# Attention in a decoder kernel: scores made twice, row sums by a ones matrix on TensorE

### What is the reference?

```python
scores = jnp.einsum('bhsd,bhtd->bhst', q, k) / jnp.sqrt(DEPTH)   # 256 x 256 per head
scores = scores + mask          # window of 64 (first), key mask (second), none (third)
attn = jax.nn.softmax(scores, axis=-1)
out = jnp.einsum('bhst,bhtd->bhsd', attn, v)
x = x + out.transpose(0, 2, 1, 3).reshape(b, s, 256) @ Wo + bo
...
```

### What was edited?

For each head the scores are made as before but without the mask, on banks 0 and 1, ten slots ahead; VectorE takes the row maxima (with a mask: two `tensor_tensor_reduce` that add the mask and take the maximum). Per four heads the negated maxima are split in two bf16 parts, turned by two small matmuls, copied by ScalarE to `shift_rows`, and stored by a DMA as two more rows of the stacked queries; the stacked keys have ones there. Then the scores are made again with the keys on partitions (98 contracted rows, mask added by a matmul), and one exponential per head writes the probabilities where the value matmul reads them. The row sums come from a second set of matmuls, with `which` (ones and zeros) in the place of the values. The four transposes of a head, the copies of its probabilities and the turning of the inverted sums go. VectorE inverts 128 x 256 sums per half batch. ScalarE takes over the first two key parts and query parts, and the values' copy; the bias of the values is folded into the output bias once. Each store of the stack is cut in two (heads 0 to 7, heads 8 to 15). The batch loop is unrolled.

```diff
-            def scores(b, i, par):
-                wait_past(pe, s_ex, at(b, RSTEP, TJ * users(i), base * RSTEP))
-                if mask is not None:
-                    nc.tensor.matmul(sbank[:, 0:TJ * cols], identb[:], mask..., start=True, stop=False, ...)
+            def scores(g, i):
+                if i % 8 == 0:
+                    pe.wait_ge(s_stk[i // 8], NSTACK * (g + 1))
+                wait_past(pe, s_mx, H * g + i - 1)
                 for j in range(TJ):
...
+            def scores_across(g, i):
+                if i % 4 == 0:
+                    pe.wait_ge(s_shd, 16 * (HEADS * g + i // 4 + 1))
+                wait_past(pe, s_ex, H * g + i - 1)
+                to = bank[2 + i % 2]
+                if maskT is not None:
+                    nc.tensor.matmul(to[:, 0:TJ * cols], identb[:], maskT..., start=True, stop=False, ...)
+                for k in range(TJ):
+                    last = nc.tensor.matmul(to[:, k * cols:(k + 1) * cols], kS[0:SHIFTED, g % 2, head_of(i), k * P:(k + 1) * P],
+                                            qS[0:SHIFTED, g % 2, head_of(i), span(cols, k)], start=maskT is None, stop=True, ...)
...
-            def transpose_probs(b, g):
-                for k in range(TJ):
-                    for j in range(TJ):
-                        last = nc.tensor.transpose(bank[2 + g % 2][...], probs[:, g % 4, j, k * P:(k + 1) * P], ident[:])
...
             def attend(g, r):
                 for k in range(TJ):
                     for c in range(4):
+                        nc.tensor.matmul(bank[4 + f][32 * c:32 * c + 32, span(cols, k)], va[...], probsT[...], ...)
+                for k in range(TJ):
+                    for c in range(4):
+                        last = nc.tensor.matmul(bank[4 + f][32 * c:32 * c + 32, lo:lo + cols], which[:, HD * s:HD * s + 32], probsT[...], ...)
...
+            def normalise_heads(g, f):
+                nc.vector.reciprocal(inverse[:], bank[4 + f][:, S:2 * S]).then_inc(s_rc, 1)
+                nc.vector.tensor_tensor(oT[:, g % 2, f, :], inverse[:], bank[4 + f][:, 0:S], ALU.mult).then_inc(s_on, 1)
...
+            def exponentials(g, i):
+                act.wait_ge(s_s2, H * g + i + 1)
+                wait_past(act, s_pv, HEADS * g + i // 4 - 1)
+                nc.scalar.activation(to, frm, ACT.Exp).then_inc(s_ex, 1)
...
+            def stack(g, f, parts):
+                for t in parts:
+                    for stack_, part, terms, split in ((kS, k_part, K_TERM, s_kpart), (qS, q_part, Q_TERM, s_qpart)):
+                        sp.wait_ge(split, NPART * g + (1, 3, 4)[t])
+                        for i, term in enumerate(terms):
+                            if term == t:
+                                sp.dma_start(stack_[16 * i:16 * i + 16, g % 2, 8 * f:8 * f + 8], part[:, t, f, :]).then_inc(s_stk[f], 16)
+            def load_shifts(g, r):
+                sp.wait_ge(s_shc, HEADS * g + r + 1)
+                sp.dma_start(qS[STACK:SHIFTED, g % 2, 8 * f + s:8 * f + 8:2, :], shift_rows[:, r % 2, :]).then_inc(s_shd, 16)
...
+            for s in slots():                      # SyncE; due(s, o): slot o of a batch, 16 slots per batch
+                if (t := due(s, -4)) is not None:
+                    load_shifts(base + t, 0)
+                if (t := due(s, -17)) is not None:
+                    stack(base + t, 0, (0,))
+                if (t := due(s, 0)) is not None:
+                    load_shifts(base + t, 1)
+                if (t := due(s, -15)) is not None:
+                    stack(base + t, 0, (1, 2))
+                if (t := due(s, -14)) is not None:
+                    stack(base + t, 1, (0, 1, 2))
+                for r in (2, 3):
+                    if (t := due(s, 4 * r - 4)) is not None:
+                        load_shifts(base + t, r)
```

More of the change, by code:

```diff
@@ L77, in decoder_kernel @@
         bk = [sb(f"bk{i}", [P, DH]) for i in range(3)]
-        bv = [sb(f"bv{i}", [P, D]) for i in range(3)]
+        bv = [sb(f"bv{i}", [P, DH]) for i in range(3)]
         bo = [sb(f"bo{i}", [P, D]) for i in range(3)]
@@ L86, in decoder_kernel @@
         va = sb("va", [P, 2, TJ, H // 2, 3 * HD])
-        neg_max = sb("neg_max", [P, H, TJ])
-        probs = sb("probs", [P, 4, TJ, S])
+        row_top = sb("row_top", [P, H, TJ])
+        masked = sb("masked", [P, 2, TJ, S], BF16)
+        shift = sb("shift", [P, 2, TJ, 2, 4], BF16)
+        shift_rows = sb("shift_rows", [8, 2, S], BF16)
+        which = sb("which", [P, 3 * HD])
         oT = sb("oT", [P, 2, DH, S])
-        sums = sb("sums", [P, 2, TJ, H])
-        rec = sb("rec", [P, TJ, H])
-        rec_b = sb("rec_b", [P, TJ, D])
+        inverse = sb("inverse", [P, S])
         NEAR = P + WINDOW
@@ L278, in decoder_kernel, with head_of @@
         STACK = HD * len(Q_TERM)
+        SHIFTED = STACK + 2
         NSTACK = 16 * (len(Q_TERM) + len(K_TERM))
         NPART = 4
[L281 to L293, removed]
+        AHEAD = 10
+        HEADS = 4
+        def head_of(i):
+            return 8 * (i // 8) + 2 * (i % 4) + i // 4 % 2
         def wait_past(engine, sem_, value):
@@ L318, in span, with slots, due, attention_dve @@
             return slice(lo, lo + cols)
-        def attention_dve(dve, L, n, cols):
+        def slots():
+            return range(-26, H * B + 24)
+        def due(s, offset):
+            t = (s - offset) // H
+            return t if (s - offset) % H == 0 and 0 <= t < B else None
+        def attention_dve(dve, L, n, cols, mask):
             norm_dve(dve, n)
@@ L324, in normalise_tokens @@
             def normalise_tokens(b):
-                wait_past(dve, s_xT, at(b, 1, 0, B * n))
+                wait_past(dve, s_xT, B * n + b)
                 for j in range(TJ):
                     nc.vector.tensor_scalar(xn[:, j, :], X[:, b * TJ + j, :], mv[:, b * TJ + j, 0:1],
[L328 to L343, removed]
@@ new lines, in key_rest, with row_max @@
+            def key_rest(g, p):
+                dve.wait_ge(s_kpart, NPART * g + 2 * p + 1)
+                if p == 0:
+                    nc.vector.tensor_tensor(kT[:], kT[:], k_part[:, 0], ALU.subtract).then_inc(s_kpart, 1)
+                else:
+                    nc.vector.tensor_tensor(k_part[:, 2], kT[:], k_part[:, 1], ALU.subtract).then_inc(s_kpart, 1)
+            def row_max(g, i):
+                dve.wait_ge(s_sc, H * g + i + 1)
+                wait_past(dve, s_shp, 2 * HEADS * g - 2 * HEADS + 2 * (i // 4 + 1))
+                src = bank[i % 2]
+                if mask is None:
+                    nc.vector.reduce_max(row_top[:, i, :], src[:, 0:TJ * cols].rearrange("p (j k) -> p j k", j=TJ), AX.X).then_inc(s_mx, 1)
+                else:
+                    for j in range(TJ):
+                        last = nc.vector.tensor_tensor_reduce(masked[:, i % 2, j, 0:cols], src[:, j * cols:(j + 1) * cols], mask[:, j, 0:cols],
+                                                              1.0, -3.0e38, ALU.add, ALU.max, accum_out=row_top[:, i, j:j + 1])
+                    last.then_inc(s_mx, 1)
@@ L405, in attention_dve @@
[L405 to L410, removed]
-            base = B * L
[L414 to L427, removed]
-                nc.gpsimd.tensor_tensor(q_part[:, 2], qT[:], q_part[:, 1], ALU.subtract).then_inc(s_qpart, 1)
-            front(0)
-            with pool.Fori(1, B) as b:
-                front(b)
@@ new lines, in attention_dve @@
+            for s in slots():
+                ahead = s + AHEAD
+                if 0 <= ahead < H * B:
+                    row_max(base + ahead // H, ahead % H)
+                for r in range(HEADS):
+                    if (t := due(s, 4 * r - 7)) is not None:
+                        shift_parts(base + t, r)
+                if (t := due(s, -25)) is not None:
+                    normalise_tokens(t)
+                if (t := due(s, -17)) is not None:
+                    key_rest(base + t, 0)
+                if (t := due(s, -16)) is not None:
+                    key_rest(base + t, 1)
+                for f in range(DH):
+                    if (t := due(s, 12 + 8 * f)) is not None:
+                        normalise_heads(base + t, f)
+                if (t := due(s, 22)) is not None:
+                    add_residual(base + t, t)
@@ new lines, in attention_pool, with add_bias, query_rest @@
+        def attention_pool(pool, L, n):
+            base = B * L
+            def add_bias(b):
+                pool.wait_ge(s_xn, NT * n + TJ * (b + 1))
+                nc.gpsimd.tensor_tensor(X[:, b * TJ:(b + 1) * TJ, :], X[:, b * TJ:(b + 1) * TJ, :],
+                                        bo[L][:].unsqueeze(1).broadcast_to([P, TJ, D]), ALU.add).then_inc(s_xb, 1)
+            def query_rest(g, p):
+                pool.wait_ge(s_qpart, NPART * g + 2 * p + 1)
+                if p == 0:
+                    nc.gpsimd.tensor_tensor(qT[:], qT[:], q_part[:, 0], ALU.subtract).then_inc(s_qpart, 1)
+                else:
```

(170 more changed lines are left out.)

312 lines of the change are left out of this document (114 added, 198 removed).

### What did one profiled run look like?

The page is one execution under the profiler, slowest core; times in us unless marked ns, Lnnn a source line. Parts: engine busy times, 40 slices in busy tenths (PEclk is TensorE's granted clock), DMA queues, the critical chain, the costliest instruction groups (busy, mean ns, idle before and its releaser), DMA issues.

```text
span 2056.9 us, 32229 instructions
## 1 busy us (share of the span) xinstructions
PE 1680.7 (82%) x10266; PEld 1334.2 (65%) x10297; DVE 1031.9 (50%) x2600; ACT 848.2 (41%) x2805; POOL 281.3 (14%) x278
## 2 busy tenths in 40 slices
PE   1888886888862999937999999999996588877799
PEld 1666664666651666626888788888885465656688
DVE  3677755777761000154544354354442477775444
ACT  1566674676740122102333233233331376675322
POOL 2212202212105011100101011011000212211000
PEclk9899998999965999977999999999998799997799
DMA  7345375355502133340000000000000545340000
GB/s 154 44 55 61 41 195 72 47 62 62 117 8 86 59 123 122 109 130 1 1 1 1 2 1 1 2 1 1 1 1 24 88 53 72 41 56 1 6 15 20
DMA packets 97118, 99.63 MB, mean 48 GB/s; under 512 B 16102, under 2 KB 90531, under 8 KB 96752
## 3 DMA queue, kind: packets, MB, share of 16 engines
q1 hardware_dynamic: 91072, 89.92, 23.8%
q0 software_dynamic: 3072, 7.45, 1.0%
q10 hardware_dynamic: 2864, 0.86, 0.2%
HBM read 42.50 MB, written 18.91 MB: 30 GB/s over the span
## 4 chain that ended last, share of the span: by engine, by line
PE 60%; DVE 17%; ACT 8%; issue 7%; DMA 3%; POOL 2%; SPq 1%; ACTq 1%; DVEq 1%; POOLq 0%
PE bank L918 5%; PE bank L930 5%; PE bank L529 4%; PE bank L491 4%; ACT probs L653 3%; PE bank L1327 3%; PE bank L1535 3%; PE bank L1545 3%; PE bank L1295 3%; DVE neg_max L383 3%; PE bank L545 3%; PE bank L1232 3%; PE bank L1270 2%; PE bank L565 2%; PE bank L518 2%
## 5 line engine op out<-in xcount | busy, mean ns | idle before, releaser
L653 ACT ACTIVATE probs<-bank,neg_max 128x256 f32<-128x256 f32 (+1 forms) x768 | 346.3, 465 | 271.4 <-DVE neg_max L383 267.2
L383 DVE TENSOR_REDUCE neg_max<-bank 128x2 f32<-128x512 f32 (+1 forms) x384 | 241.9, 639 | 190.7 <-PE bank L518 190.4
L529 PE MATMUL bank<-ident,probs 128*128 128x128 f32 x1536 | 248.3, 286 | 93.2 <-ACT probs L653 58.0
L529 PEld LDWEIGHTS bank<-ident,probs 128*128 128x128 f32 x1536 | 180.4, 146 | 129.7 <-ACT probs L653 61.2
L518 PE MATMUL bank<-arena 96*128 96x256 bf16 (+1 forms) x768 | 147.0, 274 | 23.9 <-DMA arena<-q_part 21.6
L653 ACT ACTIVATION_READ_ACCUMULATOR probs<-bank,neg_max 128x1 f32 x768 | 162.1, 211 | 0.0
L1197 POOL TENSOR_TENSOR arena<-arena,ones 128x256 f32<-128x256 f32 x64 | 55.9, 873 | 595.7 <-ACT arena L1418 595.7
L375 DVE COPY arena<-bank 128x512 f32<-128x512 f32 x192 | 130.9, 682 | 6.1 <-PE bank L529 5.6
L1232 PE MATMUL bank<-ctxs,arena 128*128 128x256 f32 (+1 forms) x512 | 121.5, 361 | 2.4 <-DVE arena L1114 1.9
L545 PE MATMUL bank<-arena,va 128*32 128x256 f32 x1536 | 115.5, 423 | 2.3 <-ACT arena L641 2.3
L518 PEld LDWEIGHTS bank<-arena 96*128 96x128 bf16 x768 | 75.2, 101 | 63.5 <-ACT probs L653 11.5
(11 more groups left out here) (289 smaller groups left out, 3335.7 us busy)
## 6 DMA issues: line engine op xcount, KB each, us to landing
arena<-k_part SPq DMA_DIRECT2D x144, 128.0 KB, 4.2
arena<-q_part SPq DMA_DIRECT2D x144, 128.0 KB, 6.3
arena<-in_L_ffn_w SPq DMA_DIRECT2D x16, 1024.0 KB, 7.8
xe_rows<-arena SPq DMA_DIRECT2D x16, 257.0 KB, 10.2
arena<-xe_rows SPq DMA_DIRECT2D x16, 257.0 KB, 8.6
out_rows<-arena SPq DMA_DIRECT2D x4, 1024.0 KB, 14.3
ctxs<-in_ctx SPq DMA_DIRECT2D x16, 256.0 KB, 6.7
arena<-out_rows SPq DMA_DIRECT2D x16, 256.0 KB, 5.9
```

The costliest lines, as they stand in the source:

```text
L383: nc.vector.reduce_max(neg_max[:, i, :], bank[SCORES[i]][:, 0:TJ * cols].rearrange("p (j k) -> p j k", j=TJ), AX.X, negate=True).then_inc( ...
L529: last = nc.tensor.transpose(bank[2 + g % 2][:, k * S + j * P:k * S + (j + 1) * P], probs[:, g % 4, j, k * P:(k + 1) * P], ident[:])
L653: nc.scalar.activation(probs[:, i % 4, j, span(cols, j)], bank[SCORES[i]][:, j * cols:(j + 1) * cols], ACT.Exp, bias=neg_max[:, i, j:j + 1 ...
```

### How long did it take before?

| what | value |
|---|---|
| time, median of 3 (lowest to highest) | 2056.86 us (2052.59 to 2057.33) |
| span of the profiled execution | 2056.9 us |
| TensorE matmul busy | 1680.7 us (82%) |
| TensorE weight loads busy | 1334.2 us (65%) |
| VectorE busy | 1031.9 us (50%) |
| ScalarE busy | 848.2 us (41%) |
| GpSimd busy | 281.3 us (14%) |
| largest DMA queue | 91072 packets, 89.92 MB, 23.8% of 16 engines |
| chain that ended last | TensorE 60%, VectorE 17%, ScalarE 8%, issue 7%, DMA 3% |

### What was predicted before the run?

TensorE was taken to bound the attentions through a chain of close dependent steps. Gains of 73 us (inner batches) and 15 (last batches), less 27 for filling, gave 61 us faster: 1996 us, range 1920 to 2065.

### Faster or slower?

The edit cost 3.1% of the run time.

The kernel after takes 2119.67 us (median of 4 runs, 2118.48 to 2122.38), against 2057.1 us for the kernel before on the same chip: 1.0311 times as long, 95% interval 1.0291 to 1.0331. It is slower by 62.6 us, where 1996 us, 61 us faster, was forecast.

What follows compares the result with a forecast made beforehand.

Steps and rivals of the forecast that it cites:

- the wait: TensorE, each inner batch: stalls near 5 us for the third shift load, so a batch takes about 28 us.
- the sign: Whole kernel: 61 us faster, 1996 us; chances 0.79 faster, 0.06 the same, 0.15 slower.
- TensorE's work hardly changes: TensorE, per head: 0.44 us removed, second scores (0.17) and a ones product (0.22) added.
- SyncE issues 28 times a batch at 0.6 us and the third shift load stands behind all 24 stores: SyncE, each batch: 17 us of issues; third load issued after 15 us, landing about 3 us later.
- TensorE's stall: TensorE, each batch: needs the third shift load 13 us after the first key part, gets it at 18; near 5 us.
- The next key parts come about seven slots (10 us) later: TensorE, after its stall: next batch's key parts follow about 10 us later, so a batch takes about 28 us.
- the forecast 73 us of gain in the inner batches: 21 inner batches: about 28 us each against 31 to 32.5, saving some 3.5 us each.
- The ends of the attentions: Per attention: last batch saves about 5 us, 15 in all; longer pipeline filling costs about 9, 27 in all.
- The rival with packets of half the size at half the rate: Stack transfers take about 25 us instead of 12, a batch 36, kernel near 2150 us; all slower outcomes 0.15.
- The other bound, stores that keep ahead of TensorE: SyncE's stores never hold TensorE up: a batch takes 24 us, kernel near 1915 us; no separate chance given.
- The estimate of 22 to 26 us of TensorE's work in a batch: Attention batches without waits: TensorE needs 1.35 to 1.65 us a head, so 22 to 26 us a batch.

### Why the prediction had the wait but not the sign

The main cause of the slowdown: a shift load brings 4 KB, the negated row maxima of four heads, to the stacked queries, and TensorE cannot make the second scores of these heads without it. The third shift load of each batch stood behind 24 stores on SyncE at 0.6 us of issue each, TensorE waited for it, and the next batch's stores could only start after TensorE had gone on. The two formed a loop of 32 to 34 us per inner batch (from the second batch of an attention to the last), where the kernel before took 30.5 to 32. With that one load moved ahead of 12 of the stores, on the same engine, the kernel takes 1992.8 us, 127 us less; with all four loads issued by ScalarE it takes 1982.05 us.

- **TensorE's work hardly changes: right, with one price read from the wrong row.** The steps between starts give 0.17 us for the first scores and 0.33 for mask and second scores, and the forecast had 0.34 + 0.17. The ones product takes 0.77 us for four heads in the windowed attention and 0.98 in the masked one, the forecast 0.86. That 0.86 was taken from a row that began where its window began: it covers 8 of the 16 matmuls of one value product, at a granted clock of 0.54 (198.76 to 200.40 us). The whole product took 1.72 us there, from 198.76 to the next start at 200.48, and 0.89 at full clock in the masked attention of the kernel after (506.25 to 507.14 us), so the forecast price came out near by luck.

```profile
198.76 1.78 PE L545 MATMUL bank<-arena,va 128*32 128x256 f32 x16
```

TensorE's busy time rose by 31 us in 1681, but with all four shift loads issued by ScalarE the same instructions keep it busy for 1656.5 us, at a mean granted clock of 0.92 in the place of 0.89: the rise is not added work. That the added work was not the cause is also shown by leaving the ones product out: 27 us less, still slower than before, with TensorE's waits for shift loads up from 100.8 to 125.7 us.

- **SyncE issues 28 times a batch at 0.6 us and the third shift load stands behind all 24 stores: right.** Forecast were 15 us to its issue and 3 to land; in a batch of the first attention 16.9 and 1.8 us were measured, 18.7 in place of 18. TensorE's stall was forecast near 5 us and was 4.2.
- **"The next key parts come about seven slots (10 us) later": this step failed.** It took 14.0 us in the windowed attention, 15.5 in the masked one (513.5 to 529.0 us) and 15.2 in the unmasked one (1828.8 to 1844.0 us). Two things were missed by using the mean slot. The stretch after the wait is not an average one: TensorE has the transposes of the next tokens, a value and a ones product, and the projections of the next queries and keys in it, 1.75 us each, and then ScalarE needs 2.6 us more until the first key part is stored. And it begins at half clock.

Stretches of TensorE after its 4.18 us wait in the kernel after (us; busy of the engines; granted clock; DMA share; GB/s):

```profile
142.60:146.10 3.50, 3.46 (x17) 2.60 (x17) 1.45 (x9) 1.23 (x3) 0.00 (x0) 0.50 0.00 1
146.20:148.60 2.40, 2.40 (x33) 1.35 (x32) 0.08 (x2) 0.97 (x2) 0.00 (x0) 0.54 0.00 0
148.70:156.60 7.90, 7.90 (x79) 5.91 (x75) 5.11 (x21) 4.90 (x11) 1.16 (x1) 1.00 0.01 4
```

The same instructions, from the second scores of the ninth head to the next first key store, in the kernel whose shift loads ScalarE issues, where TensorE does not wait and has full clock (windowed, masked, unmasked):

```profile
148.60:159.90 11.30, 11.30 (x126) 8.35 (x124) 7.94 (x39) 7.22 (x17) 2.43 (x2) 1.00 0.15 37
440.30:454.10 13.80, 13.51 (x128) 9.01 (x126) 8.64 (x38) 8.36 (x18) 2.44 (x2) 1.00 0.16 45
1676.60:1689.40 12.80, 12.19 (x121) 8.11 (x119) 8.09 (x16) 8.32 (x18) 2.43 (x2) 1.00 0.19 50
```

So the stretch was 1.3 to 3.8 us longer than forecast even at full clock, and with the lower level, 1.2 of 2.4 GHz, behind the wait it took 2.7, 1.7 and 2.4 us more. That level holds for about 6 us in this batch and 3.5 us in the masked one (granted clock 0.52 from 513.5 to 517 us). The wait of 4 us thus costs some 6 to 7, and all of it lies in the loop. The term was 10 us and measured 14 to 15.5, so a batch took 32 to 34 us, not 28: the forecast 73 us of gain in the inner batches (counted as 21) became a loss of 35 us in 18. This is where the sign went.

- **The ends of the attentions: too low.** Forecast were 27 us for filling less 15 for the last batches, 12 us in all; 27 us were measured. The split was not as forecast: from the last batch's first key store to the last residual add the three attentions take 41 us more together, where 15 were to be saved. From the first batch's first key store to the second's they take 27 us less, and the masked attention's first key store comes 13 us later after the end of the first attention.
- **The rival with packets of half the size at half the rate: it did not come.** Cut stores land in 2.4 us (median), where whole ones took 5.4 in the kernel before, and the third load landed 1.8 us after its issue: it had waited for the issues of the stores ahead of it, not for their bytes. (By the forecast's own sum a batch of 36 us gives about 2160 us, not 2150.) With whole stores in the kernel after bytes did matter: a shift load took 5.05 us to land, and the kernel 2101.88 us.
- **The other bound, stores that keep ahead of TensorE: right in kind, low by 67 us.** It was put near 1915 us at 24 us a batch. With the loads issued by ScalarE the inner batches take 24.7, 28.5 and 26.6 us at 93 to 98% busy on TensorE, and the kernel 1982.05 us. The estimate of 22 to 26 us of TensorE's work in a batch was thus too low for two of the three attentions; in the masked one the work alone fills the 28 us forecast with the wait.

The Trainium skill, in "DMA: Bandwidth & Descriptors", section "Issuing engines are not separate DMA queues", says that DMAs of all issuing engines run on the same 16 DMA engines and interleave, and that issuing from several engines only saves sequencer time, "which is usually small relative to the DMA itself". The first half agrees with the run in which SyncE issued whole stores and ScalarE the loads: a load took 4.6 us behind SyncE's bytes. The second half is no guide here: a store of 64 KB costs 0.6 us to issue and lands in 2.4 us, but the third load stood behind 16.9 us of such issues and of waits between them. Issuing the four loads from ScalarE was worth 138 us, and a change of order on SyncE, which saves no sequencer time, was worth 127.

What stays open: how much of the 41 us at the ends of the attentions is work or waiting and how much only the earlier store of the last batch, and what the batches would take with the wait in place but the clock held up; no run had that.

### What carries over to other kernels?

When a small transfer is on the path and large ones are not, look at what stands ahead of it on its issuing engine: count issues times the time of one, and then the bytes in flight. If the large transfers are themselves released by the engine that waits, this is a loop, and its length is the time of a batch: sum it from the actual instructions between the wait and the release, at the clock granted after a wait, and not by a mean slot. Reordering two lines may be worth more than the rewritten computation.

### What did the runs show of the hardware?

- Issuing a store costs SyncE 0.6 us whether it moves 64 or 128 KB, and a shift load of 4 KB costs it 0.65 us.
- Cutting 128 KB stores into 64 KB ones cut a packet's mean time in the windowed attention to a quarter, for nearly the same bytes (7.87 and 7.37 MB): over 100 to 250 us the largest queue had 8640 packets and 44.1% of 16 engines before, 122 ns each, and 16192 packets and 20.1% after, 30 ns each. The kernel after with whole stores had 8704 packets and 43.6%, 120 ns. A packet's time can hold waiting for the others in flight, so this is no rate. The cut stores land in 2.4 us at the median, the whole ones in 5.4.
- Behind waits of 4.0 to 4.6 us TensorE ran at a granted clock of 0.50 to 0.54 for 3.5 to 6 us before 1.00 was granted again; stretches of 11.3 to 13.8 us at full clock took 1.7 to 2.7 us longer with it.
- `RECIPROCAL` on VectorE took 1752 ns for 128 x 256 from PSUM, and 342 ns for 128 x 32 from SBUF in the kernel before: 48 of the large ones are 84.1 us of VectorE; TensorE's output projections waited 15.9 us in all for what VectorE makes of them.

```profile
L379 DVE RECIPROCAL inverse<-bank 128x256 f32<-128x256 f32 x48 | 84.1, 1752 | 27.3 <-PE bank L615 27.3
```
